# A two-layer transformer on one core: routing of the last expert layer inside the grouped attention's steps, and a causal mask added by one matmul per head

## The chip, the cores and the metric

One core of one Trainium2 chip runs the whole program. The metric is the device time of one execution in microseconds; the kernel before stands by the median of three runs. A profiled execution of it gives the trace that is read here.

Names: TensorE (PE) multiplies matrices, PEld is its loading of weights; VectorE is DVE, ScalarE is ACT, GpSimd is POOL, SyncE (SP) issues most DMAs. Each engine works its own instructions in order and waits on semaphores that the others raise.

## What is computed

Two layers, each an attention and an expert layer behind a layer norm, with residual sums, over 16 sequences of 256 tokens of 256 channels (4096 tokens, 32 tiles of 128):

```python
x = x + lightning_attention(layernorm(x))          # first layer, not touched
x = x + experts_32_top_8(layernorm(x))             # not touched
x = x + grouped_attention(layernorm(x))            # 16 query heads, 4 key heads of 128, rms norm, rotary, causal
h = layernorm(x)                                   # last expert layer
scores = softmax(h @ gate_w.T)                     # 16 experts
topk_w, topk_idx = top_k(scores, 2)
y = sum over the two experts e of topk_w * (silu(h @ g_e) * (h @ u_e)) @ down_e
y = y + swiglu(h @ shared_gate_up) @ shared_down
x = x + y
```

## The kernel before

Every product of full precision is made of three matmuls of a rounded operand ("high", float32r) and its rest ("low"); so an operand is first cast by ScalarE (high) and then subtracted by VectorE (low), or by GpSimd for the large expert weights. Five blocks follow one another, with all engines meeting between two of them: lightning attention, the 32 experts, grouped_phase, route, run_experts, fetch_back (the last three within routed_phase).

**grouped_phase (L1003)** goes through 16 steps `t`, one sequence (two tiles) each, in a loop of 8 turns of two steps. The order on each engine is written out by hand, by a counter `s` over the 16 heads and some more. On TensorE at `s`: transposes of the probabilities of head s-3, scores of head s, at even `s` up to 10 a projection of the q of two later heads, the values of head s-4; after head 11 the first part of the output projection (12 heads are in parts 0 and 1, 4 in part 2); at s = 12 the transposes of the next step's normalised rows, from s = 16 on the next step's projections of k (two) and of the first q (two), then output part 1, the projections of v (two), output part 2. Scores of one head are two products (128 queries with 128 keys, 128 queries with 256) and a mask matmul behind each (L1199: the identity times a tile of -1e30 above the diagonal).

On VectorE at `s`: the maximum of head s (L1443, L1444), the inverse of the sum of head s-1 (L1449), at odd `s` the three products of a rotation (`rotated`: L1423, L1098 twice), at even `s` the sum of the rotation (`rope_sum`, L1430) and the low part of an attention pair (`low_attn`, L1407); the next step's statistics at s = 5, its normalise at s = 9, the output sum `add_part` (L1417) at s = 12, `low_hT` (L1401) at s = 14. On ScalarE: the exponentials (L1313), the division (L1321), the copies of transposed probabilities (L1327) and of raw q and k (L1305), the high parts.

All projections, transposes of rows and output parts ("fills") go in turn to two PSUM banks; `bank_free` lets a fill wait until the fill two before has been read. There are 16 fills a step.

**route (L1541)** runs behind it in 8 steps of four tiles: SyncE loads the stored result again; VectorE takes statistics, GpSimd the inverse deviation, VectorE normalises; TensorE transposes, ScalarE and VectorE make the high and low parts, TensorE computes the 16 logits (L1686); softmax, the two largest (`choose`), a count of earlier picks by matmuls with triangular and all-one matrices (`ranks`), from that the row numbers of each token in a buffer sorted by expert (`place`), and the weights. GpSimd scatters the rows by indirect DMA (L1643). Beside it the expert weights are split: gu by ScalarE and GpSimd in four pieces (L1650), down in two and the shared weights by ScalarE and VectorE (L1888). At the end VectorE makes a table of the 80 blocks (`make_table`, L1840 to L1866) and the places of the results (`find_results`).

**run_experts (L1918)** works 80 blocks of 128 sorted rows, each by its expert's weights from the table; **fetch_back (L2080)** gathers the results, adds the shared expert and stores.

Of the kernel before, what the change touches and what calls it, by code (L numbers as in the profile page):

```python
# [4 lines left out]
F32 = mybir.dt.float32  # L5
F32R = mybir.dt.float32r
# [60 lines left out]
def move_x(sp, steps, tiles, src, dst, xin, results_at, loaded, result_ready, results, stored, behind=None, beside=None):  # L67
# [24 lines left out]
    load(0, 0)  # L92
    store(steps - 1, 1)
    sp.wait_ge(stored, 16 * (steps + 1))
    sp.wait_ge(loaded[0], 16 * (steps // 2 + 1))
# [907 lines left out]
def grouped_phase(nc, banks, w, weights_loaded, weights_value, split_loaded, next_weights, src, dst):  # L1003
# [14 lines left out]
    F_T, F_K, F_Q, F_V, F_OUT = 7, 8, 10, 13, (6, 12, 15)  # L1018
    FILLS = 16
# [6 lines left out]
    with ExitStack() as ctx:  # L1026
# [7 lines left out]
        xout = sb("xout", [P, T, C])  # L1034
# [58 lines left out]

        def rotate(eng, r, d, side):
# [8 lines left out]
        @block.sync  # L1103
        def _(sp):
            move_x(sp, STEPS, T, src, dst, xin, [xout[:], xout[:]], loaded, result_ready, 1, stored, next_weights)

        @block.gpsimd
        def _(pool):
# [26 lines left out]
            with pool.Fori(0, STEPS // 2) as i:  # L1135
                for u in range(2):
                    inverse_deviation(2 * i + u + 1)

        @block.tensor
        def _(pe):  # L1140
            def bank_free(loops, f):

                if loops is None:
                    if f >= 2:
                        pe.wait_ge(*((hT_ready, 1), (raw_ready, 1), (raw_ready, 2), (raw_ready, 3), (raw_ready, 4))[f - 2])
                    return
                k = f - PROLOGUE - 2
                if k == -2:
                    pe.wait_ge(v_ready, 2 * (loops + 1))
                elif k == -1:  # L1150
                    pe.wait_ge(result_ready, loops + 1)
                elif k in F_OUT:
                    pe.wait_ge(part_added, 2 * loops + F_OUT.index(k) + 1)
                elif k < F_T:
                    pe.wait_ge(raw_ready, loops * ROPES + ROPE_PROLOGUE + k + 1)
                elif k == F_T:
                    pe.wait_ge(hT_ready, loops + 2)
                elif k < F_V:
                    pe.wait_ge(raw_ready, loops * ROPES + ROPE_PROLOGUE + k - 1)
                else:  # L1160
                    pe.wait_ge(v_ready, 2 * loops + 3 + k - F_V)

            def transpose_hn(loops, f, n):
                pe.wait_ge(hn_ready, T * (n + 1))
                bank_free(loops, f)
                out = proj_banks[f % 2][:].rearrange("p (k t) -> p k t", k=KT)
# [7 lines left out]
            def project(loops, f, wt, pair):  # L1174

                bank_free(loops, f)
                for c in range(2):
                    ch = 2 * pair + c
                    for k, a, b in products:
                        last = nc.tensor.matmul(proj_banks[f % 2][:, c * TOK:(c + 1) * TOK], wt[a][:, k, ch * HD:(ch + 1) * HD],  # L1180
# [4 lines left out]
            def project_v(loops, f, j):  # L1185
                bank_free(loops, f)
                for k, a, b in products:
                    last = nc.tensor.matmul(proj_banks[f % 2][:], hT[a][:, k, j * P:(j + 1) * P], wv[b][:, k, :],
# [3 lines left out]
            def scores(g, hd):  # L1192
# [3 lines left out]
                for tile, c0, keys in ((0, 0, P), (1, P, TOK)):  # L1196
                    nc.tensor.matmul(s[:, c0:c0 + keys], qh[:, tile * P:(tile + 1) * P], kv[:, 0:keys], start=True, stop=False)  # L1197

                    last = nc.tensor.matmul(s[:, c0 + keys - P:c0 + keys], w["ident_bf"][:], w["masked"][:],  # L1199
                                            start=False, stop=True)  # L1200
# [22 lines left out]
            def project_out(t, part):  # L1223
                f, (first, end) = PROLOGUE + F_OUT[part], PARTS[part]
                pe.wait_ge(attn_copied, t * PAIRS + end + 2)
                bank_free(t, f)
                sums = [(hd, a, b) for hd in range(2 * first, 2 * end) for a, b in HALVES]
                for j in range(T):
                    for hd, a, b in sums:
                        at = (hd % 2) * TOK + j * P  # L1230
                        last = nc.tensor.matmul(proj_banks[f % 2][:, j * C:(j + 1) * C], attn[a][:, hd // 2 % HELD, at:at + P],  # L1231
# [20 lines left out]
            with pe.Fori(0, STEPS // 2) as i:  # L1252
                for u in range(2):
                    t = 2 * i + u
                    for s in range(HQ + 4):
                        if 3 <= s < HQ + 3:
                            transpose_probs(t * HQ + s - 3, s - 3)
                        if s < HQ:
                            if s == 0:
                                pe.wait_ge(roped, t * ROPES + ROPE_PROLOGUE - 1)  # L1260
                            elif s == 2:
                                pe.wait_ge(roped, t * ROPES + ROPE_PROLOGUE)
                            elif s % 2 == 0:
                                pe.wait_ge(roped, t * ROPES + ROPE_PROLOGUE + s // 2 - 1)
                            scores(t * HQ + s, s)
                        if s % 2 == 0 and s // 2 < PAIRS - 2:
                            project(t, PROLOGUE + s // 2, wq, 2 + s // 2)
                        if s == HQ - 4:
                            transpose_hn(t, PROLOGUE + F_T, t + 1)
                        if s == HQ:  # L1270

                            pe.wait_ge(hT_ready, t + 2)
                            project(t, PROLOGUE + F_K, wk, 0)
                        if s == HQ + 1:
                            project(t, PROLOGUE + F_K + 1, wk, 1)
                        if s == HQ + 2:
                            project(t, PROLOGUE + F_Q, wq, 0)
                        if s == HQ + 3:
# [1221 lines left out]
```

## Time and profile before

| | us |
|---|---|
| median of three runs (2788.1 to 2790.2) | 2788.16 |
| profiled execution | 2792.93 |
| its span, first to last instruction | 2791.1 |
| TensorE busy in the span | 2455.4 (88%) |
| VectorE | 1833.3 (66%) |
| ScalarE | 1241.5 (44%) |
| GpSimd | 289.9 (10%) |
| mean granted clock of TensorE | 0.938 |

Matmuls are pipelined and their ends are modelled, so the distance between the starts of two is their price, not the length of one. A row of the timeline gives the start, the duration, the engine, the line and what is written from what; in brackets stands the idle time of the engine before it and what ended it.

### The profile page before, as it was taken

How to read it: one execution, taken by the hardware profiler on the slowest of the kernel's cores; microseconds unless marked ns; L12 is line 12 of the kernel's file. 1: busy time of each engine (PE TensorE's matmuls, PEld its weight loads, DVE VectorE, ACT ScalarE, POOL GpSimd, SP SyncE). 2: the span in 40 equal slices, each digit the busy share in tenths (PEclk: the TensorE clock that was granted, in tenths of full speed). 3: DMA queues.
4: the chain of work that ended last, by engine and by line, in shares of the span. 5: the costliest groups of instructions: out<-in, count | busy, mean ns of one | idle time of the engine just before them, and what ended most of it. 6: DMA issues, size and time to landing. Idle time of an engine off the chain costs nothing. (4 is left out here: it accounts for less than half of the span.)

```text
span 2791.1 us, 51843 instructions
## 1 busy us (share of the span) xinstructions
PE 2455.4 (88%) x17168; PEld 2176.2 (78%) x17168; DVE 1833.3 (66%) x4573; ACT 1241.5 (44%) x3422; POOL 289.9 (10%) x356
## 2 busy tenths in 40 slices
PE   6999499999999999959999999999999973349988
PEld 5777388888888888848888888888888873349977
DVE  5777666556556656557777777677777764466656
ACT  3222333333333333336676666666666651113422
POOL 3111200000000000000000000000000006520044
PEclk9999699999999999979999999999999995569999
DMA  4100804034044040040000000000000023223354
GB/s 186 37 30 23 301 1 155 23 134 155 2 155 155 1 156 16 1 189 9 9 9 9 9 9 9 9 9 9 9 10 16 9 55 123 88 79 124 124 167 150
DMA packets 91170, 193.00 MB, mean 69 GB/s; under 512 B 9548, under 2 KB 31308, under 8 KB 90060
## 3 DMA queue, kind: packets, MB, share of 16 engines
q1 hardware_dynamic: 84771, 172.92, 17.4%
q0 software_dynamic: 6144, 16.79, 1.8%
q8 instruction: 148, 2.42, 0.4%
q14 instruction: 107, 0.87, 0.1%
HBM read 72.23 MB, written 117.44 MB: 68 GB/s over the span
## 5 line engine op out<-in xcount | busy, mean ns | idle before, releaser
L357 ACT CAST f_h_high<-f_gated 128x256 fp32r<-128x256 f32 x384 | 142.6, 407 | 417.5 <-DVE f_gated L529 417.5
L512 DVE TENSOR_TENSOR f_gated<-f_silu,bank 128x512 f32<-128x512 f32 x193 | 132.7, 687 | 289.6 <-PE bank L264 247.2
L1313 ACT ACTIVATE ga_probs<-bank,ga_bias 128x128 f32<-128x128 f32 (+1 forms) x512 | 214.3, 431 | 184.7 <-DVE ga_bias L1444 182.8
L1197 PE MATMUL bank<-ga_kr,ga_q 128*128 128x128 f32 (+1 forms) x1024 | 239.7, 345 | 17.4 <-issue 12.0
L306 PE MATMUL bank<-down_low,f_h_high 128*128 128x256 f32 x768 | 219.0, 285 | 4.9 <-DVE f_h_low L535 4.9
L306 PE MATMUL bank<-f_down_high,f_h_low 128*128 128x256 f32 x768 | 216.5, 282 | 0.0
L306 PE MATMUL bank<-f_down_high,f_h_high 128*128 128x256 f32 x768 | 216.0, 281 | 0.0
L1321 ACT ACTIVATE ga_probs<-ga_probs,ga_rinv 128x128 f32<-128x128 f32 (+1 forms) x512 | 207.6, 466 | 0.0
L1098 DVE TENSOR_TENSOR ga_by_sin<-ga_raw,sin_q 64x512 f32<-64x512 f32 x260 | 178.2, 686 | 8.1
L344 ACT ACTIVATE f_silu<-bank 128x512 f32<-128x512 f32 x193 | 115.1, 596 | 138.6 <-PE bank L264 138.4
L1197 PEld LDWEIGHTS bank<-ga_kr,ga_q 128*128 128x128 f32 x1024 | 156.0, 193 | 24.4 <-issue 19.5
L1207 PE MATMUL bank<-ident,ga_probs 128*128 128x128 f32 x768 | 131.2, 280 | 42.0 <-ACT ga_probs L1321 38.0
L264 PE MATMUL bank<-f_hT_low,f_gate_high 128*128 128x512 f32 x386 | 155.6, 403 | 9.5 <-issue 4.5
L535 DVE TENSOR_TENSOR f_h_low<-f_gated,f_h_high 128x256 fp32r<-128x256 f32 x384 | 146.4, 423 | 26.2
L1231 PE MATMUL bank<-wo_low,ga_attn_high 128*128 128x256 f32 x512 | 147.8, 289 | 15.7 <-ACT ga_raw L1305 13.2
L1180 PE MATMUL bank<-ga_hT_low,ga_wq_high 128*128 128x256 f32 x520 | 158.9, 306 | 2.0 <-DVE wq_low L1412 2.0
L1219 PE MATMUL bank<-ga_probsT,ga_v 128*128 128x256 f32 x512 | 158.6, 392 | 0.0
L306 PEld LDWEIGHTS bank<-down_low,f_h_high 128*128 128x128 f32 x768 | 145.7, 190 | 14.6 <-DVE f_h_low L535 7.3
L264 PE MATMUL bank<-f_hT_high,gate_low 128*128 128x512 f32 x386 | 156.6, 406 | 0.0
L264 PE MATMUL bank<-f_hT_high,up_low 128*128 128x512 f32 x386 | 154.3, 400 | 0.0
L952 DVE TENSOR_TENSOR la_weighted<-bank,la_decay 128x384 f32<-128x384 f32 x256 | 126.0, 549 | 42.8 <-PE bank L788 42.4
L529 DVE TENSOR_TENSOR f_gated<-f_gated,f_by_unit 128x256 f32<-128x256 f32 x384 | 146.1, 422 | 11.2 <-issue 4.7
(337 smaller groups left out, 7424.2 us busy)
## 6 DMA issues: line engine op xcount, KB each, us to landing
rows_by_expert<-zeros SPq DMA_DIRECT2D x8, 9472.0 KB, 28.7
ex_xb<-rows_by_expert SPq DMA_DIRECT2D x80, 128.0 KB, 2.0
results_by_expert<-ex_y SPq DMA_DIRECT2D x80, 128.0 KB, 1.7
gu<-in_gu SPq DMA_DIRECT2D x1, 5632.0 KB, 25.8
f_xin<-x_after SPq DMA_DIRECT2D x9, 512.0 KB, 4.6
ga_xin<-x_after SPq DMA_DIRECT2D x17, 256.0 KB, 3.8
la_xin<-in_x SPq DMA_DIRECT2D x16, 256.0 KB, 2.6
x_after<-la_xout SPq DMA_DIRECT2D x16, 256.0 KB, 2.0
```

Source lines behind the costliest of these rows:

```text
L264: last = nc.tensor.matmul(banks_of[r][0:m], wt[a][:, k, j * P:j * P + m], hT[c][:, b, k, :], start=((k, a, c) == products[0]), stop=((k, a ...
L306: last = nc.tensor.matmul(y_banks[k // 2][:, (k % 2) * C:(k % 2 + 1) * C], h[a][0:m, r, k * P:(k + 1) * P], down[c][0:m, j, :], start=(j = ...
L357: nc.scalar.copy(h[0][0:m, r, at], gated[0:m, r, at]).then_inc(high_h_ready, 1)
L529: nc.vector.tensor_tensor(gated[0:m, r, at], gated[0:m, r, at], by_unit[0:m, u, at], ALU.mult).then_inc(whole_ready, 1)
L535: nc.vector.tensor_tensor(h[1][0:m, r, at], gated[0:m, r, at], h[0][0:m, r, at], ALU.subtract).then_inc(h_ready, 1)
L1098: return eng.tensor_tensor(by_sin[to, r], raw[frm, r], w[f"sin_{side}"][frm].unsqueeze(1).to_broadcast([half, 2, TOK]), ALU.mult)
L1180: last = nc.tensor.matmul(proj_banks[f % 2][:, c * TOK:(c + 1) * TOK], wt[a][:, k, ch * HD:(ch + 1) * HD], hT[b][:, k, :], start=((k, a, b ...
L1197: nc.tensor.matmul(s[:, c0:c0 + keys], qh[:, tile * P:(tile + 1) * P], kv[:, 0:keys], start=True, stop=False)
L1219: nc.tensor.matmul(out, v[:, 0, cols], probsT[:, hd % 2, 0:TOK], start=True, stop=False)
L1231: last = nc.tensor.matmul(proj_banks[f % 2][:, j * C:(j + 1) * C], attn[a][:, hd // 2 % HELD, at:at + P], wo[b][:, hd, :], start=((hd, a, ...
L1313: last = nc.scalar.activation(probs[:, r, c], s[:, c], ACT.Exp, bias=bias[:, r, tile:tile + 1], accum_out=rsum[:, r, tile:tile + 1])
L1321: last = nc.scalar.activation(probs[:, r, cols], probs[:, r, cols], ACT.Identity, scale=rinv[:, r, tile:tile + 1])
```

## The change

The mask: the second product of a head's scores no longer starts a group of its own, and one matmul adds both masks, with a 256-column operand (the mask tile twice) and an output of two stretches of 128 columns, 256 apart.

The routing becomes a class whose tiles live across both blocks and which works two tiles a time. Step t of the grouped attention, for t from 1 to 15, also routes the tiles of step t-1 from `xout`, which is still in SBUF: VectorE's statistics at s = 0, normalise at s = 3, low parts at s = 6 and 8, shift at s = 10, divide at s = 12, largest at s = 13, choose at s = 14, place at s = 16, number and weigh among the tail; TensorE's transposes at s = 5 and 7, logits at s = 9, ranks at s = 15; ScalarE's high parts at s = 5 and 7 and the exponential at s = 11; GpSimd's inverse deviation, and at the end of each step four indirect DMAs and the store of rows. There are 20 fills a step, in an order of their own. Step 0 (no routing) and step 15 (no next step: no projections of k, q and v) stand outside the loop, which has 7 turns.

The block `route` is gone. run_experts begins with the routing of the last two tiles, the table, and the splitting of the weights: gu in 16 pieces (ScalarE, then GpSimd, four of them before the scatter and twelve behind it), down in 16 (eight ahead of the first block, eight in the first eight), the shared weights at block 24 and find_results at block 28.

```diff
 def scores(g, hd):
     for tile, c0, keys in ((0, 0, P), (1, P, TOK)):
-        nc.tensor.matmul(s[:, c0:c0 + keys], ..., start=True, stop=False)
-        last = nc.tensor.matmul(s[:, c0 + keys - P:c0 + keys], w["ident_bf"][:], w["masked"][:], start=False, stop=True)
+        nc.tensor.matmul(s[:, c0:c0 + keys], ..., start=(tile == 0), stop=False, skip_group_check=True)
+    own = s[:, 0:4 * P].rearrange("p (b c) -> p b c", c=2 * P)[:, :, 0:P]
+    last = nc.tensor.matmul(own, w["ident_bf"][:], w["masked"][:], start=False, stop=True, skip_group_check=True)

+FILLS = ("q2", "q3", "q4", "rows0", "q5", "rows1", "q6", "logits", "q7", "out0", "T", "ranks", "k0", "k1", "q0", "q1", "out1",
+         "v0", "v1", "out2")

 # VectorE, step t, n = t - 1
+if routes and s == 0:
+    dve.wait_ge(result_ready, t + 1)
+    routing.statistics(dve, n, xout)
+if routes and s == 3:
+    routing.normalise(dve, n, xout)
+if routes and s in (6, 8):
+    routing.low(dve, n, (s - 6) // 2, bank_of(t, f"rows{(s - 6) // 2}"))
+if routes and s == 10:
+    dve.wait_ge(proj_ready, filled(t, "logits"))
+    routing.shift(dve, n, bank_of(t, "logits"))
...
+if routes and s == 14:
+    routing.choose(dve, n)
+if routes and s == 16:
+    dve.wait_ge(proj_ready, filled(t, "ranks"))
+    routing.place(dve, n, bank_of(t, "ranks"))

 # GpSimd
+routing.inverse_deviation(pool, t - 1)
 inverse_deviation(t + 1)
+routing.scatter(pool, t - 1, sorted_x, rows_of)

 # run_experts, VectorE, ahead of the blocks
+routing.statistics(dve, LAST, xout)
+routing.normalise(dve, LAST, xout)
+for k in range(KT):
+    routing.low(dve, LAST, k, banks[k])
...
+routing.number(dve, LAST)
+make_table()
+routing.weigh(dve, LAST)
+for e in range(E1 // 2):
+    low_down(e)
 low_x(0)

 # run_experts, GpSimd
+routing.inverse_deviation(pool, LAST)
+for e in range(4):
+    low_gu(e)
+routing.scatter(pool, LAST, sorted_x, rows_of)
+for e in range(4, E1):
+    low_gu(e)
```

`scatter` issues four indirect DMAs and one store, and waits for the landing of all. `number` makes the row numbers, `weigh` the two weights of a token; `divide`, `largest` and `choose` are the softmax and the two largest.

## Rows read from the trace of the kernel before

**Rows 1.** Busy time by stretch; length, busy us of PE, PEld, DVE, ACT, POOL, clock, DMA.

```profile
1244.00:2285.60 1041.60, 971.85 (x7040) 882.46 (x7040) 762.03 (x1744) 701.48 (x2279) 47.61 (x112) 1.00 0.03 9
...
2288.70:2484.00 195.30, 61.45 (x320) 56.77 (x320) 103.70 (x428) 30.48 (x34) 98.39 (x84) 0.50 0.33 107
2489.90:2664.00 174.10, 173.19 (x1276) 170.35 (x1276) 108.59 (x319) 69.65 (x239) 0.00 (x0) 0.99 0.38 119
```

**Rows 2.** Timeline of a pair of heads: start us, us, engine, line [idle before].

```profile
1649.72 0.69 DVE L1423 TENSOR_TENSOR ga_by_cos<-ga_raw,cos_q 128x512 f32<-128x512 f32 x1 [0.49 <-ACT ga_raw L1305]
...
1653.57 0.37 ACT L1313 ACTIVATE ga_probs<-bank,ga_bias 128x128 f32<-128x128 f32 x1 [1.15 <-DVE ga_bias L1444]
...
1655.22 0.55 PE L1207 MATMUL bank<-ident,ga_probs 128*128 128x128 f32 x3 [0.84 <-ACT ga_probs L1321]
```

**Rows 3.** Timeline: the routing stage's first DMA and the experts' first gate_up matmul.

```profile
2288.74 0.81 SPq L1618 DMA_DIRECT2D ro_xin<-x_after  x2
...
2489.93 0.66 PE L1979 MATMUL bank<-gu_low,ex_hT_high 128*128 x1 [0.44 <-issue]
```

**Rows 4.** Timeline of VectorE and GpSimd: normalise alone, and operations beside long GpSimd ones.

```profile
2399.79 1.38 DVE L1765 TENSOR_SCALAR ro_rows<-ro_xin,ro_mv,ro_rstd 128x256 f32<-128x256 f32 x4 [3.80 <-DMA rows_by_expert<-ro_rows,idx]
...
2304.00 6.12 POOL L1650 TENSOR_TENSOR gu_low<-gu,gu_high 128x2816 fp32r<-128x2816 f32 x1
...
2306.41 4.82 DVE L1765 TENSOR_SCALAR ro_rows<-ro_xin,ro_mv,ro_rstd 128x256 f32<-128x256 f32 x4
...
323.93 6.71 POOL L217 TENSOR_TENSOR down_low<-down,f_down_high 128x3072 fp32r<-128x3072 f32 x1 [2.00 <-ACT f_down_high L328]
323.99 6.70 DVE L434 TENSOR_TENSOR f_cum<-f_cum 128x24 f32<-128x24 f32 x1
```

**Rows 5.** Timeline of TensorE: the first and the last of 24 logit matmuls.

```profile
2452.35 0.38 PE L1686 MATMUL bank<-router_low,ro_hT_high 128*128 128x16 f32 x1 [7.96 <-DVE ro_hT_low L1774]
...
2457.28 0.36 PE L1686 MATMUL bank<-ro_router_high,ro_hT_high 128*128 128x16 f32 x1
```

**Rows 6.** Timeline of VectorE: first and last of a four-tile step, sum to weights.

```profile
2401.09 0.21 DVE L1784 TENSOR_REDUCE ro_rsum<-ro_expd 128x4 f32<-128x64 f32 x1
...
2406.72 0.22 DVE L1831 TENSOR_REDUCE weights<-ro_comb 128x4 f32<-128x64 f32 x1
```

**Rows 7.** Timeline of VectorE: first and last of the table; half of down_low.

```profile
2466.40 0.17 DVE L1840 TENSOR_TENSOR ro_count<-ro_next_slot,first_slot 128x16 f32<-128x16 f32 x1
...
2475.80 0.20 DVE L1866 TENSOR_SCALAR table<-ro_expert 128x80 int32<-128x80 f32 x1
...
2421.95 4.42 DVE L1888 TENSOR_TENSOR down_low<-down,down_high 88x4096 fp32r<-88x4096 f32 x1
```

**Rows 8.** Timeline of VectorE around the start of a step.

```profile
1634.00 0.69 DVE L1417 TENSOR_TENSOR ga_xout<-bank,ga_xout 128x512 f32<-128x512 f32 x1 [2.15 <-PE bank L1231]
...
1638.79 0.29 DVE L1443 TENSOR_REDUCE ga_bias<-bank 128x1 f32<-128x128 f32 x1 [1.68 <-PE bank L1199]
```

**Rows 9.** Timeline: scores of head 15 on TensorE, low_hT on VectorE.

```profile
1676.93 0.39 PE L1197 MATMUL bank<-ga_kr,ga_q 128*128 128x128 f32 x2
...
1677.99 0.86 DVE L1401 SCALAR_TENSOR_TENSOR ga_hT_low<-bank,ln_weight,ga_hT_high 128x256 fp32r<-128x256 f32 x2
```

**Rows 10.** Timeline of TensorE: 128-column score passes and the mask behind them, two heads.

```profile
1508.09 0.39 PE L1197 MATMUL bank<-ga_kr,ga_q 128*128 128x128 f32 x2
1508.31 0.22 PE L1199 MATMUL bank<-masked,ident_bf 128*128 128x128 bf16 x1
...
1508.91 0.44 PE L1197 MATMUL bank<-ga_kr,ga_q 128*128 128x128 f32 x2
1509.19 0.22 PE L1199 MATMUL bank<-masked,ident_bf 128*128 128x128 bf16 x1
```

**Rows 11.** Timeline of a step's tail: output projection on TensorE, its sum on VectorE.

```profile
1689.26 0.39 PE L1231 MATMUL bank<-wo_low,ga_attn_high 128*128 128x256 f32 x1 [0.83 <-ACT ga_raw L1305]
...
1694.37 0.69 DVE L1417 TENSOR_TENSOR ga_xout<-bank,ga_xout 128x512 f32<-128x512 f32 x1
```

More of the change, by code:

```diff
@@ L1375, in _ @@
+                    step(2 * i + u + 1)
+            step(STEPS - 1, more=False)
         @block.vector
@@ L1506, in routed_phase @@
-def routed_phase(nc, banks, w, w_loaded, w_value, down_loaded, shared_loaded, held, src, dst, rows_of, sorted_x, sorted_y, load_rest):
-    T = 4
-    TOK = T * P
-    STEPS = NT // T
-    idx, result_at, weights, table = held["idx"], held["result_at"], held["weights"], held["table"]
-    gu_raw, gu_low, down_raw, down_low = w["gu"], w["gu_low"], w["down"], w["down_low"]
+            routing.begin(dve)
+            step(0, 0, 0, routes=False)
+            with dve.Fori(0, (STEPS - 2) // 2) as i:
+                for u in (1, 0):
+                    step(2 * i + 2 - u, u, i + 1)
@@ L1515, in routed_phase @@
+            step(STEPS - 1, 1, STEPS // 2, more=False)
+def routed_phase(nc, banks, w, routing, xout, down_loaded, shared_loaded, held, src, dst, rows_of, sorted_x, sorted_y, load_rest):
+    result_at, table = held["result_at"], held["table"]
     names = "shared_gate", "shared_up", "shared_down"
@@ L1918, in run_experts @@
[L1918 removed]
+        with ExitStack() as ctx:
+            run_experts(nc, sb_in(ctx, "ex"), sem_in(ctx, "ex"), ctx, banks, w, routing, xout, down_loaded, shared_loaded, names,
+                        shared_high, table, result_at, sorted_x, sorted_y, rows_of, load_rest)
+        with ExitStack() as ctx:
+            fetch_back(nc, sb_in(ctx, "fb"), sem_in(ctx, "fb"), ctx, banks, w, shared, result_at, routing.weights, src, dst, rows_of,
+                       sorted_y, 4, NT // 4)
@@ L1919, in run_experts @@
+def run_experts(nc, sb, sem, ctx, banks, w, routing, xout, down_loaded, shared_loaded, names, shared_high, table, result_at,
+                sorted_x, sorted_y, rows_of, load_rest):
     RING, LAG = 4, 8
     D = HALF1
+    LAST = NT // routing.T - 1
+    SHARED_AT = E1 + 8
+    gu = sb("gu_high", [P, E1, KT, GU1], F32R), w["gu_low"]
+    down = sb("down_high", [P, E1, 2, C], F32R), w["down_low"]
+    scratch = sb("scratch", [P, NT * K1 * E1])
+    count, count_blocks, ends, shorter = (sb(name, [P, E1]) for name in ("count", "count_blocks", "ends", "shorter"))
+    expert, begin = sb("expert", [P, BLOCKS]), sb("begin", [P, BLOCKS])
+    moved = sb("moved", [P, NT * K1])
@@ new lines, in low_down @@
+        def low_down(e):
+            dve.wait_ge(down_high_ready, e + 1)
+            nc.vector.tensor_tensor(down[1][0:D, e], w["down"][0:D, e], down[0][0:D, e], ALU.subtract).then_inc(down_split, 1)
+        routing.statistics(dve, LAST, xout)
+        routing.normalise(dve, LAST, xout)
+        for k in range(KT):
+            routing.low(dve, LAST, k, banks[k])
+        dve.wait_ge(logits_ready, 1)
+        routing.shift(dve, LAST, banks[2])
+        routing.divide(dve, LAST)
+        routing.largest(dve)
@@ L2067, in _ @@
+        routing.choose(dve, LAST)
+        dve.wait_ge(ranks_ready, 1)
+        routing.place(dve, LAST, banks[3])
+        routing.number(dve, LAST)
+        make_table()
+        routing.weigh(dve, LAST)
+        for e in range(E1 // 2):
+            low_down(e)
         low_x(0)
@@ L2069, in _ @@
         for i in range(BLOCKS + 2):
+            if i < E1 // 2:
+                low_down(E1 // 2 + i)
+            if i == SHARED_AT:
+                for k, (name, high) in enumerate(zip(names, shared_high)):
+                    dve.wait_ge(shared_high_ready, k + 1)
+                    chain.add(nc.vector.tensor_tensor(w[f"{name}_low"][:], w[name][:], high[:], ALU.subtract))
+            if i == SHARED_AT + 4:
+                find_results()
             if i < BLOCKS:
```

1043 lines of the change are left out of this document (525 added, 518 removed).

## The prediction

> **What bounds the kernel now.** I read the stages first [rows 1]. The grouped attention takes 1041.6 us of the 2791.1 us span with TensorE busy for 971.9 of them at the full clock. The routing stage behind it takes 195.3 us with TensorE busy for 61.5, VectorE for 103.7 and GpSimd for 98.4, at a granted clock of 0.50: no engine is full, a chain of short steps is. The expert stage takes 174.1 us with TensorE busy for 173.2. The change takes work from the stage that is latency, and puts it into the one that is full.
>
> Then one step of the grouped stage. A sixteenth of its row is 65.1 us a step, with VectorE busy for 47.6, TensorE for 60.7, ScalarE for 43.8 [rows 1]. VectorE's 17 us look like room, but the timeline of a pair of heads shows a ring: VectorE's rotation waits 0.49 for ScalarE's copy of q, ScalarE's exponential waits 1.15 for VectorE's maximum, TensorE's transposes wait 0.84 for ScalarE's division [rows 2]. An operation that VectorE runs behind a rotation lengthens that ring one for one; one that falls into the 0.5 us wait is free.
>
> **The routing stage goes.** From its first DMA to the first gate_up matmul of an expert lie 2489.93 - 2288.74 = 201.2 us [rows 3]. In its place stands the routing of the last two tiles, ahead of the experts, in series:
> - statistics 1.1, GpSimd's inverse deviation 1.7, normalise 0.7: 3.5 (normalise is half of the 1.38 of four tiles [rows 4]; the other two are estimates by the like steps ahead of it).
> - Transposes, high and low parts: 2.2. Logits: the matmuls of a four-tile step stand 0.215 us apart (24 between 2452.35 and 2457.28, clock 0.50) [rows 5], so 12 take 2.6, and 0.35 until VectorE sees them.
> - From the maximum to the row numbers: 5.2. A four-tile step needs 5.85 us on VectorE from the sum to the last weight [rows 6]; numbers come before the weights.
> - The table: 2466.40 to 2476.00 = 9.6 before [rows 7], with one clamp and four extra instructions from the split into halves 10.7.
> - Weights 1.2, then eight pieces of down_low, 4.42 / 8 = 0.55 each [rows 7], with gaps 4.7; then low_x and the first matmul 0.9. The load of x behind the table (about 4.5) lies beside these.
> Together 32 us.
>
> **A lock comes on top.** GpSimd now makes gu_low in 16 pieces of 6.12 / 4 = 1.53 us [rows 4]. VectorE's four normalisations issued beside such a piece took 4.82 instead of 1.38, and a two-tile operation on 24 elements, both inputs in SBUF, that issued 0.06 behind a GpSimd instruction of 6.71 lasted 6.70 [rows 4]. The first four pieces follow the inverse deviation directly, so normalise meets two: +3. The other twelve start some 8 us behind the row numbers (four indirect DMAs of about 1.3 and their landing) and lie on the end of the table, the weights and the first five down_low pieces. The next piece is always ready, so each of VectorE's 12 operations there that read SBUF only can meet a new one. Bounds: one wait, 1.5, to twelve, 18.4; I take 13, near the upper end, since both rows show waits for the whole piece. The Trainium skill (SBUF — State Buffer, Who interferes with whom) says that of VectorE's tensor_tensor only one with two SBUF inputs contends with GpSimd, and that whichever is second blocks fully; the row of the 24 elements agrees. By that rule the two engines alternate, and its sum is 16 for this term in place of 13.
> The lead-in is then 32 + 3 + 13 = 48, and the removal is worth 201.2 - 48 = **153 us** (from 147 to 168).
>
> **Fourteen steps carry a routing step** (1 to 14; step 0 has none, 15 is apart). Followed along one step:
> - Statistics fall into VectorE's 1.68 us wait ahead of the second maximum [rows 8]: free. Normalise, 0.7, stands behind a rotation: +0.7 on the ring. The two low parts (0.43 each: half of the 0.86 of low_hT, same shape [rows 9]) and shift (0.45) stand in front of a rotation, in its 0.5 us wait: about free; if that wait is gone, 1.3 in all. ScalarE's second high part pushes an exponential by 0.3.
> - TensorE gets four transposes and 12 logit matmuls; at half of 0.215 they take 16 x 0.107 = 1.7. With two banks for 20 fills, each fill waits for the reader of the last but one: the second row transpose waits for the first low part, 0.45 beyond the idle time that is there.
> - The mask: the two 128-column score passes take 0.22 us to the mask where a full-precision product stands before them, 0.28 where a mask does [rows 10]. One mask of 256 columns has the columns of two, and one such return is saved: 0.06 per head, 0.7 in the first twelve. No row has a strided output. Bounds over 256 heads: a gain of 15 us, to a loss of 28 if its columns took double time (0.11 per head); I take the gain, as nothing in the 0.06 pitch of a mask depends on where it writes.
> - At the first output projection TensorE is so behind by about 2.2: ring and matmuls overlap, they don't add fully.
> - Head 15: TensorE's rank matmuls wait for the picks. Scores of head 15 start at 1676.93 and take about 1; low_hT ends at 1678.85 [rows 9]; before it VectorE now also ran divide (0.75) and part of largest, and after it choose takes 0.75 up to the picks: some 1.8 us that TensorE waits, with attend, transposes and the k projection queued behind it, and 0.3 for the four matmuls.
> - The second k projection needs the bank that the ranks hold until place has read them, behind low_attn of pair 5: 1.1, part of it there anyway.
> - The tail: TensorE's second output projection already waits 0.83 for a copy that waits for VectorE, and VectorE runs from the k rotations to the second part (1694.37) without a pause [rows 11], so number (six small operations, 1.0) delays that part and, behind it, the second v projection. Weigh (1.2) fits into VectorE's 2.15 us wait before the step's last sum [rows 8].
> Sum per step: 2.2 + 1.8 + 0.3 + number 1.0 + 0.2 left of place = **5.5**, from 3 to 8; 14 x 5.5 = **+77**. The scatter and the store of rows go to GpSimd's queue behind the next step's inverse deviation, and ahead of the following one; some 9 us, begun at number, end before the next step's statistics (about 10 us later).
>
> **The rest.** Step 15 drops the k, q and v projections and rotations of a step that doesn't exist: -5 against today's last step, net of its routing. Step 0: -0.5. The experts get eight high/low pairs of down in their first blocks (VectorE is busy for 108.6 / 80 = 1.4 of 174.1 / 80 = 2.2 us a block [rows 1]; 0.6 more brings it near), the shared weights (2.7 on VectorE) and find_results (4.0, of which some 3 show): **+7**, from 2 to 12. A loop of 7 turns between two separate steps against 8 turns: 0, within 4. The load of gu that ScalarE now awaits is issued 32 us ahead of the first scores: nothing.
>
> **Sum:** -153 + 77 - 5 - 0.5 + 7 = -74.5. The profiled execution is 2792.93 us (span 2791.1 and 1.8 around it), 4.8 above the median of 2788.16; 2792.9 - 74.5 = 2718.4 for it, **2713.7 against the median**.
>
> **Rivals.**
> 1. Routing hides fully: steps cost TensorE's 1.7 + 0.3 less the mask's 0.9, about 1.1: 15 us for 77: 2652. For it: VectorE's 17 us of idle time. Against: the ring. Chance 0.10.
> 2. No lock: the lead-in is 35 at most, 2698 to 2701. For it: each row shows one wait, and none shows a second piece met behind it. Against: both waits lasted as long as the piece [rows 4]. 0.18.
> 3. The strided mask costs double: 0.11 for a gain of 0.06, 256 heads, 43 less what waits hide: 2740. 0.05.
> 4. All that VectorE gets is serial: 5 us from sum to weights (5.85 for four tiles [rows 6]; the operations are short) and 3 for the rest, with TensorE's 2 in full: 10 a step, 140: 2777. 0.06.
> 5. **Slower:** the two fill banks become the bound. If rows, logits, ranks and k each wait until VectorE, by then a pair of heads late, has read the bank, four times half of the 5.5 us from a rotation to the transposes behind it [rows 2] and TensorE's own 2 make 13 a step, 182: 2819. It decides from (153 + 5.5 - 7) / 14 = 10.8 us a step on. Against: these readers stand at most one head behind TensorE today. 0.04.
> 6. The change doesn't take the steps off: if the scatter's landing held up the next step's normalise, GpSimd's wait would show there; the 9 us end in time, 0.01, near rival 5.
>
> **Numbers.** The forecast holds 0.56, from 2690 to 2745. With rivals 2 and 3 and some of 1 and 4 the range is 2662 to 2762. A measurement of this kernel can tell 0.2% (5.6 us) from no change. Faster: all but rivals 5 and 6 and a little of 4, 0.93; within 0.2%: 0.02; slower 0.05.
>
> **What would show it.** Steps of about 70 us with 1.5 to 2 us of TensorE idle before the rank matmuls; 45 to 50 us from the last step's result to the first gate_up matmul, with down_low pieces of 2 us beside GpSimd's; experts of 181 us. Steps under 67 make rival 1 right, over 75 rivals 4 or 5; low pieces of 0.6 beside GpSimd's make rival 2 right; mask matmuls followed 0.2 us later make rival 3 right.

## The result and the profile after

The changed kernel takes **2692.18 us** (median of four runs, 2689.03 to 2701.14) beside 2788.13 for the kernel before on the same chip: a ratio of **0.966**, with a 95% interval from 0.9636 to 0.9684. Forecast were 2713.7 and a range from 2662 to 2762; the forecast's own range was 2690 to 2745. The profiled execution took 2690.73 with a span of 2689.1, 102.0 below the span before.

First the stages, in the order of [rows 1]: the grouped attention with the routing in its steps, the stretch from its last sum to the first gate_up matmul, and the experts. Columns are length, busy us (and count) of PE, PEld, DVE, ACT, POOL, granted clock, DMA share, GB/s.

```profile
1244.00:2331.70 1087.70, 969.55 (x7011) 877.69 (x7010) 840.00 (x2286) 702.42 (x2307) 128.42 (x210) 0.99 0.06 19
2331.70:2381.90 50.20, 5.53 (x25) 4.15 (x25) 36.54 (x67) 18.75 (x31) 29.92 (x20) 0.52 0.46 117
2381.90:2561.20 179.30, 175.15 (x1276) 170.13 (x1276) 121.52 (x336) 74.36 (x248) 6.87 (x4) 0.99 0.36 113
```

VectorE has 78 us more work in the first stage than in [rows 1] and TensorE, for all its new matmuls, 2.3 less; the stage is 46 longer. So it is waits that grew, not TensorE's work, and they can be listed. The next two fences are the same view of both kernels, over the 14 steps from the end of step 0 to the end of step 14 (before 1310.9 to 2222.3, after 1307.8 to 2273.1): what TensorE waited for, in total, times, longest.

Before:

```profile
PE bank L1207 <- ACT ga_probs L1321: 33.0, 35, 1.4
PE bank L1197 <- issue: 12.0, 7, 1.9
PE bank L1231 <- ACT ga_raw L1305: 11.5, 14, 0.8
PE bank L1231 <- DVE ga_attn_low L1407: 2.1, 13, 0.2
PE bank L1207 <- DVE ga_hT_low L1401: 1.9, 7, 0.3
```

After:

```profile
PE bank L1472 <- ACT ga_probs L1607: 37.7, 54, 1.4
PE bank L1169 <- DVE ro_chosen_bf L1159: 23.4, 14, 1.7
PE bank L1101 <- DVE ro_hT_low L1109: 15.0, 14, 1.1
PE bank L1461 <- issue: 12.9, 6, 2.6
PE bank L1452 <- DVE x_attended L1711: 10.9, 14, 0.8
PE bank L1444 <- DVE ro_next_slot L1187: 6.5, 10, 0.7
```

The stretch grew from 911.4 to 965.3 us, by 53.9, and the listed waits from 60.5 to 106.4, by 45.9; where the other 8.0 lie, the list does not show. Three lines are new in name and place: the rank matmuls wait for the picks (1.67 in each step), the second row transposes for the first low part (1.07), the second k projection for the place step (0.65, in ten steps). The 0.83 of [rows 11], output part 1 waiting for raw q, is gone, and 0.78 ahead of the second v projection stands in its place.

The stretch between the two stages, of after (timeline of VectorE, GpSimd and TensorE; start, duration):

```profile
2331.02 0.69 DVE L1711 TENSOR_TENSOR x_attended<-bank,x_attended 128x512 f32<-128x512 f32 x1 [2.43 <-PE bank L1496]
2337.76 0.75 DVE L1076 BATCH_NORM_STATS2 ro_stats<-x_attended 128x6 f32<-128x256 f32 x2 [6.05 <-PEq L1258]
2340.14 3.33 POOL L1932 TENSOR_TENSOR gu_low<-gu,ex_gu_high 128x704 fp32r<-128x704 f32 x2
2340.31 3.32 DVE L1095 TENSOR_SCALAR ro_rows<-x_attended,ro_mv,ro_rstd 128x256 f32<-128x256 f32 x2 [1.40 <-POOL ro_rstd L1089]
...
2364.67 18.27 POOL L1932 TENSOR_TENSOR gu_low<-gu,ex_gu_high 128x704 fp32r<-128x704 f32 x9 [4.66 <-DMA rows_by_expert<-ro_rows,ro_idx]
2364.90 16.49 DVE L2140 TENSOR_TENSOR down_low<-down,ex_down_high 88x512 fp32r<-88x512 f32 x8
2381.87 0.66 PE L1959 MATMUL bank<-gu_low,ex_hT_high 128*128 x1 [13.02 <-DVE ex_hT_low L2059]
```

From the last sum (its end, 2331.71) to the first gate_up matmul lie 50.2 us. Before, the same stretch went from the end of this sum,

```profile
2285.60 0.69 DVE L1417 TENSOR_TENSOR ga_xout<-bank,ga_xout 128x512 f32<-128x512 f32 x1 [2.15 <-PE bank L1231]
```

to 2489.93 [rows 3]: 203.6 us. The 16.49 us for eight pieces of down_low, 2.07 each, and the 3.32 for two normalisations are the suspects for a lock, since GpSimd's gu_low lies beside both.

Put together, of the span: the stretch to the experts -153.5 (203.6 - 50.2), steps 1 to 14 +53.9, step 15 -5.4 (64.0 to 58.6), everything up to the end of step 0 -3.1 (1310.9 to 1307.8), the experts +5.4 (174.0 to 179.3), the rest +0.7: -102.0.

### The profile page after: what moved, and what is told of

It is laid out like the page before. It is cut to its first block and busy times, and to the rows that moved or that the text cites. A ratio compares the mean times of both kernels' runs of the same rounds, so it can differ in the third digit from the quotient of the medians.

```text
span 2689.1 us, 51961 instructions
## 1 busy us (share of the span) xinstructions
PE 2396.3 (89%) x16848; PEld 2116.9 (79%) x16848; DVE 1857.1 (69%) x4774; ACT 1236.0 (46%) x3455; POOL 309.3 (12%) x393
## 5 line engine op out<-in xcount | busy, mean ns | idle before, releaser
L1461 PE MATMUL bank<-ga_kr,ga_q 128*128 128x128 f32 (+1 forms) x1024 | 211.5, 330 | 18.0 <-issue 12.9
L265 PE MATMUL bank<-f_hT_high,f_gate_high 128*128 128x512 f32 x386 | 153.0, 396 | 0.0
L1461 PEld LDWEIGHTS bank<-ga_kr,ga_q 128*128 128x128 f32 x1024 | 135.6, 193 | 21.8 <-issue 14.3
```

The source lines that it names most:

```text
L265: last = nc.tensor.matmul(banks_of[r][0:m], wt[a][:, k, j * P:j * P + m], hT[c][:, b, k, :], start=((k, a, c) == products[0]), stop=((k, a ...
```

## The experiments

The end of step 0 lies between 1300 and 1310 us in the traces below, though nothing ahead of it differs; totals carry these few us, so the verdicts rest on lengths within a trace. Two are used: "a step" is the length from last sum to last sum of a step that has no turn of the loop ahead of it (the loop runs two steps a turn; the other step is mostly 2 to 5 us longer), and "the lead-in" is the stretch from the last sum of the stage to the first gate_up matmul.

| kernel | median, us | ratio to before (95%) | a step | mean of steps 1 to 14 | lead-in |
|---|---|---|---|---|---|
| before | 2788 | 1 | 64.0 | 65.10 | 203.6 |
| changed | 2692.18 | 0.966 (0.9636 to 0.9684) | 67.6 | 68.95 | 50.2 |
| mask_alone | 2786.31 | 0.9991 (0.9982 to 1.0) | 63.8 | 64.80 | 203.4 |
| two_masks | 2702.02 | 0.9682 (0.9669 to 0.9696) | 68.1 | 69.82 | 48.9 |
| lock_apart | 2675.42 | 0.9602 (0.9588 to 0.9616) | 67.6 | 68.92 | 38.5 |
| normalise_twice | 2698.58 | 0.9682 (0.9665 to 0.9698) | 68.2 | 69.90 | 48.6 |
| normalise_in_gap | 2672.41 | 0.9601 (0.9581 to 0.962) | 66.9 | 68.19 | 48.9 |
| row_low_early | 2697.09 | 0.968 (0.9664 to 0.9696) | 67.9 | 69.51 | 48.9 |
| picks_early | 2674.8 | 0.959 (0.9576 to 0.9604) | 66.7 | 68.16 | 50.1 |
| picks_place_early | 2680.47 | 0.9617 (0.9601 to 0.9633) | 66.5 | 68.28 | 48.9 |
| number_late | 2689.12 | 0.9657 (0.9639 to 0.9676) | 67.4 | 68.72 | 53.1 |
| all_moved | 2649.73 | 0.9507 (0.9489 to 0.9525) | 65.6 | 66.77 | 40.7 |
| all_and_stats | 2642.19 | 0.9481 (0.9468 to 0.9494) | 64.9 | 66.14 | 40.7 |
| last_number_early | 2637.45 | 0.9467 (0.945 to 0.9484) | 64.9 | 66.11 | 36.5 |

**The lock (lock_apart).** The changed kernel with one wait more on GpSimd:

```diff
 routing.scatter(pool, LAST, sorted_x, rows_of)
+pool.wait_ge(down_split, E1 // 2)
 for e in range(4, E1):
     low_gu(e)
```

> The changed kernel with GpSimd's last twelve pieces of gu_low held until VectorE has made its first eight pieces of down_low. Theory of the lock: the eight pieces take 0.55 us each instead of 2.07, the first expert matmul starts 12 us earlier (38 us behind the last sum instead of 50), the total falls by 12: 2680. Theory without a lock: the pieces are as long by themselves, the start stays and the total is 2692. Third: the lock goes, but the gate and up matmuls of the blocks from 4 on wait for pieces of gu_low that now come later: -12 and up to 6 back, 2680 to 2686.

The same part of VectorE's and TensorE's timeline, of lock_apart:

```profile
2356.77 4.90 DVE L2141 TENSOR_TENSOR down_low<-down,ex_down_high 88x512 fp32r<-88x512 f32 x8
2361.60 0.74 DVE L2060 TENSOR_TENSOR ex_hT_low<-bank,ex_hT_high 128x256 fp32r<-128x256 f32 x2
2362.16 0.66 PE L1960 MATMUL bank<-gu_low,ex_hT_high 128*128 x1 [1.52 <-DVE ex_hT_low L2060]
```

The same eight operations take 4.90 in place of 16.49, and the lead-in is 11.6 shorter: the theory of the lock. The lock's own size moves, though: eight kernels of the table have this order there; in the changed kernel and picks_early the eight operations take 16.4 to 16.5, in the other six 15.2, and that is the 1.3 between the lead-ins of 50.2 and 48.9. One of the six, number_late:

```profile
2361.96 15.20 DVE L2140 TENSOR_TENSOR down_low<-down,ex_down_high 88x512 fp32r<-88x512 f32 x8
```

So the wait is worth 10.3 to 11.6. The experts (180.6 against 179.3) lost at most 1.3 by the later pieces, so the third reading does not hold. The span fell by 20.0 (2689.1 to 2669.1); 7.6 of that lie ahead of the end of step 0 and have nothing to do with the edit.

**The mask (mask_alone, two_masks).** The change of the mask put into the kernel before, by the lines of the diff that touch `scores` and `masked`; and the changed kernel with the two mask matmuls of before.

> The kernel before with the change of the mask alone: one mask matmul of 256 columns with a strided output for two of 128. Theory of the prediction: 0.06 us saved per head wherever TensorE sets the pace, at most 256 x 0.06 = 15 us: about 2773 to 2780. Theory of the ledger: TensorE's waits in a step grew by 3.4 us and its routing matmuls by 2.0, yet the step grew by 3.85 only, so the mask must give back about 1.5 us a step, 24 us: about 2764. Rival: a strided output costs double per column, 28 us more: 2816; or the ring of the pair sets the pace and nothing moves: 2788.

Two neighbouring heads of mask_alone on TensorE, and the 14 steps of before and of mask_alone as windows (before is the first of them):

```profile
1501.18 0.82 PE L1197 MATMUL bank<-ga_kr,ga_q 128*128 128x128 f32 x4
1501.84 0.27 PE L1201 MATMUL bank<-masked,ident_bf 128*128 128x256 bf16 x1
1501.94 0.82 PE L1197 MATMUL bank<-ga_kr,ga_q 128*128 128x128 f32 x4
```

```profile
1310.90:2222.30 911.40, 848.89 (x6163) 770.88 (x6162) 667.37 (x1526) 614.92 (x1995) 41.66 (x98) 1.00 0.03 10
```

```profile
1304.30:2211.50 907.20, 829.95 (x5939) 748.42 (x5938) 667.08 (x1527) 614.04 (x1995) 41.66 (x98) 1.00 0.03 10
```

From head to head it is 0.76 us (1501.18 to 1501.94), where [rows 10] have 0.82 (1508.09 to 1508.91): the price of 0.06 a head was right, and the strided output costs nothing that shows. TensorE is busy 18.9 us less, yet the stretch is only 4.2 shorter, because the waits for the divided probabilities took most of it:

```profile
PE bank L1208 <- ACT ga_probs L1322: 42.3, 55, 1.4
```

42.3 in place of 33.0. So the rival of the ring is nearer than both of my theories: 0.2 a step, and of the whole 2.5 us, which the interval (0.9982 to 1.0) barely tells from nothing.

> The changed kernel with the two masks of before. If the mask gives 0.06 us a head, at most 15 us more than 2692, that is 2700 to 2707, and steps of 66 to 71 instead of 65.1; if the mask gives 1.5 us a step as the ledger of waits says, 2714; if the ring hides it, 2692.

Undone in the changed kernel, the mask costs 0.5 a step (68.1 against 67.6), and 0.87 in the mean of the 14 steps, with more stretches at half clock (nine against five; below). The total is about 10 higher, though the two intervals overlap. So in the changed kernel the single mask is worth some 7 to 12 us by the steps of these two traces, near the 0.7 a step of the forecast; why more than in the kernel before was not tried.

**The ring (normalise_twice, normalise_in_gap).** A second normalise behind the rotation, and the one normalise moved ahead of it:

```diff
 # normalise_twice
 if routes and s == 3:
+    routing.normalise_again(dve, n, xout)   # the same two operations, into hT_low
     routing.normalise(dve, n, xout)
```

```diff
 # normalise_in_gap, VectorE, step
+if routes and s == 3:
+    routing.normalise(dve, n, xout)
 if s % 2 == 1 and s // 2 < PAIRS - 2:
     rotated(t, ROPE_PROLOGUE + s // 2)
-if routes and s == 3:
-    routing.normalise(dve, n, xout)
```

> The changed kernel with VectorE's normalise of the routing done twice in each of the 15 steps that route (the first time into a tile that is written over later): 0.7 us more of VectorE's time behind a rotation. Theory of the ring: one for one, a step grows by 0.7, the total by 10: about 2702. Rival, VectorE's 17 us of idle time take it: steps as long as in the changed kernel (67.6 and 70.2), 2692.

> The changed kernel with the routing's normalise put ahead of the rotation at place 3 of a step, where VectorE waits 1.13 us for ScalarE's copy of q, instead of behind it. GpSimd's inverse deviation is there 3.8 us earlier. Theory of the ring: 0.7 us behind a rotation becomes 0.7 in an idle time, each of 14 steps is 0.65 shorter (67.0 in place of 67.6), 9 us in all: 2683. Rival: the operation isn't what the ring waits for, steps stay: 2692.

What TensorE waited for the divided probabilities in the 14 steps, first in normalise_twice, then in normalise_in_gap (37.7 in the changed kernel):

```profile
PE bank L1479 <- ACT ga_probs L1614: 45.5, 53, 1.4
```

```profile
PE bank L1472 <- ACT ga_probs L1607: 29.7, 30, 1.4
```

Doubled, the operation makes a step 0.65 longer (67.6 to 68.2); moved into the idle time, 0.7 shorter (66.9). 0.7 us of VectorE behind a rotation is 0.7 us of the step, and the same 0.7 ahead of it is nothing: the theory of the ring, from both sides. (The 67.6, 68.2 and 66.9 are steps without a stretch at half clock.) The total of normalise_twice rose by 6.4 where 10 were expected; that of normalise_in_gap fell by 19.8 where 9 were (its step 0 ended 6.9 earlier, unrelated; the 14 steps are 10.6 shorter).

**The fill bank (row_low_early).**

```diff
+if routes and s == 5:
+    routing.low(dve, n, 0, bank_of(t, "rows0"))
 if more and s == STATS:
     statistics(t + 1, 1 - u, before)
-if routes and s in (6, 8):
-    routing.low(dve, n, (s - 6) // 2, bank_of(t, f"rows{(s - 6) // 2}"))
+if routes and s == 8:
+    routing.low(dve, n, 1, bank_of(t, "rows1"))
```

> The changed kernel with the first low part of the transposed rows moved from place 6 to place 5 of a step, ahead of the statistics of the next step; it is what TensorE's second row transposes wait 1.07 us for. Theory of the fill bank: the wait goes, 0.6 to 1.07 us a step, 8 to 15 in all: 2677 to 2684. Rival, the ring: the maximum of head 6 comes 0.33 us later, the following transposes wait instead, 0 to 3 us in all: 2689 to 2692.

The line of L1101 (15.0 us) is gone from the waits, and this one has grown from 37.7:

```profile
PE bank L1472 <- ACT ga_probs L1607: 53.7, 66, 1.4
```

16 us more there, and a step is 0.3 longer, not shorter: the rival. The 1.07 us at the second row transposes were hardly a cost of the bank; without them TensorE waits as long for the ring. The edit also puts 0.43 us of VectorE's time behind a rotation, which by the theory of the ring costs that much, so some 0.1 a step may have been the bank's: an estimate, the two were not tried apart.

**The rank matmuls (picks_early, picks_place_early).**

```diff
+if routes and s == 14:
+    routing.choose(dve, n)
+if routes and s == 16:                       # picks_place_early only
+    dve.wait_ge(proj_ready, filled(t, "ranks"))
+    routing.place(dve, n, bank_of(t, "ranks"))
 if s >= 6 and s % 2 == 0:
     low_attn(t, (s - 6) // 2)
 ...
-if routes and s == 14:
-    routing.choose(dve, n)
-if routes and s == 16: ...
```

> The changed kernel with the choice of the two experts (choose) put ahead of the low part of attention at place 14 of a step, into VectorE's idle 1.37 us. Theory of the wait: the 1.67 us that TensorE waits ahead of the rank matmuls in each of 14 steps (0.89 in the last) go, and with them the five stretches of 3.41 us in which the granted clock was 0.50 behind that wait: -24 to -31 us, 2661 to 2668. Rival: TensorE then waits at the next place, for the low part of the transposed rows ahead of the k projection or for the place step: -5 to -10, 2682 to 2687.

TensorE no longer waits for the picks, but the second k projection now waits for place in every step, for 1.20:

```profile
PE bank L1444 <- DVE ro_next_slot L1187: 16.7, 14, 1.2
```

A step is 0.9 shorter, not 1.7, the 14 steps 11 us; four stretches at half clock are left of five. Neither theory holds in full: half of the wait was the step's, half went to the next wait. (The total fell by 17.4, between the two forecasts.)

> The kernel with the choice moved ahead, and the place step too put ahead of the low part of attention at place 16, since TensorE's second k projection waited 1.20 us for it in each step. Theory that TensorE's waits add up: 1.2 us a step less, 17 us below that kernel's 2675: 2658. Theory of VectorE's tail: from the first k rotation to the second part of the sum VectorE runs without a pause, so TensorE only waits longer ahead of the second v projection (1.8 us instead of 0.78) and no more than 0.3 a step is won, 4 us: about 2671.

In picks_place_early that wait is gone too, and these stand in the list:

```profile
PE bank L1452 <- DVE x_attended L1711: 12.4, 14, 0.9
PE bank L1496 <- ACT ga_raw L1591: 11.5, 14, 0.8
```

The 0.83 ahead of output part 1 that [rows 11] show is back, and the wait at the second v projection has grown from 0.78 to 0.88: a step gains 0.24 more. The total did not follow: 2680.47 is 5.7 above picks_early, where 4 below was the lower of the two expected gains. (The mean of the 14 steps, 68.28, is not below that of picks_early, 68.16, either; one step behind a turn of the loop is 72.8 long here, with half the clock for 6.8 us. What else made the total longer stays open.) By the step it is the theory of VectorE's tail, with its 1.8 us of waiting in two places: from the first k rotation on VectorE is the slower, and TensorE earlier mostly means TensorE waiting.

**The numbering (number_late).**

```diff
 rotated(t, ROPE_PROLOGUE + PAIRS)
-if routes:
-    routing.number(dve, n)
 ...
 add_part(t, 1, xout[:]).then_inc(part_added, 1)
+if routes:
+    routing.number(dve, n)
```

> The changed kernel with the numbering of rows put behind the second part of the sum, instead of ahead of it (1.0 us of VectorE's time). Theory of VectorE's tail, the term of 1.0 in the prediction: TensorE's wait of 0.78 ahead of the second v projection goes, 0.8 to 1.0 us a step, 11 to 14 in all: 2678 to 2681. Rival: number cost nothing, since the step's total in the changed kernel left no room for it; the wait moves to the last output projection or to the step's start: 2692.

The wait at the second v projection is gone, and half of it stands at output part 2, which now waits for VectorE's copy of v:

```profile
PE bank L1496 <- DVE ga_v L1732: 7.0, 14, 0.5
```

A step is 0.24 shorter; the total, 3 us lower where 11 to 14 were expected, can't be told from that of the changed kernel. And the end of the stage changed, which neither theory named; VectorE's last sum and the first statistics behind it:

```profile
2323.89 0.69 DVE L1711 TENSOR_TENSOR x_attended<-bank,x_attended 128x512 f32<-128x512 f32 x1 [2.43 <-PE bank L1496]
2334.84 0.75 DVE L1076 BATCH_NORM_STATS2 ro_stats<-x_attended 128x6 f32<-128x256 f32 x2 [10.27 <-PEq L1258]
```

The idle time there is 10.27 in place of 6.05: 4.2 us of the gain are given back ahead of the experts (the lead-in grew by 2.9, since the eight down_low pieces took 15.2 here).

**All together (all_moved, all_and_stats, last_number_early).** The moves of normalise, choose, place and number, GpSimd's pieces held behind both normalise and the first eight pieces of down_low; then the next step's statistics, too, ahead of the rotation at s = 5; then the numbering of the last step back where the changed kernel has it (`if routes and not more` ahead of the sum, `if routes and more` behind it).

> The changed kernel with the five moves together: normalise into the idle time, choice and place ahead of the low parts of attention, numbering behind the second part of the sum, and GpSimd's pieces of gu_low held until normalise and the first eight pieces of down_low are done. Theory, the moves add: -0.65 and -1.04 a step from the single moves, up to -0.8 more since numbering now stands in VectorE's tail alone, 14 steps, -24 to -35; ahead of the experts -11.6 and -2.6 (normalise 0.7 instead of 3.3): 2643 to 2654. Rival, each move hands its time to the next wait: -8 for the steps and -12 ahead of the experts: 2672.

A step is 2.0 shorter, the sum of the single moves (0.7 + 0.9 + 0.24 + 0.24 = 2.1): the moves add. GpSimd and VectorE of all_moved where the lock had lain on normalise:

```profile
2314.40 0.73 DVE L1095 TENSOR_SCALAR ro_rows<-x_attended,ro_mv,ro_rstd 128x256 f32<-128x256 f32 x2 [1.39 <-POOL ro_rstd L1089]
2315.21 1.67 POOL L1932 TENSOR_TENSOR gu_low<-gu,ex_gu_high 128x704 fp32r<-128x704 f32 x1 [0.97 <-DVE ro_rows L1095]
```

0.73 for 3.32: 2.6 us. Some 0.5 of it comes back at once, because the pieces, now later, lie beside VectorE's divide, which took 0.19 in the changed kernel:

```profile
2321.12 0.72 DVE L1140 TENSOR_TENSOR ro_probs<-ro_expd,ro_rinv 128x32 f32<-128x32 f32 x1
```

The lead-in is 40.7, where 50.2 - 11.6 - 2.6 = 36.0 were expected.

> The same with the statistics of the next step's rows (1.15 us at place 5, of the kernel before too) put ahead of the rotation there, into an idle time of 1.13 us. Theory of the ring: 0.7 to 1.1 us a step less than with the five moves, 10 to 15 in all: 2630 to 2642. Rival: the ring is by then held by ScalarE or TensorE and the step gains 0.2 or less: within 3 of the five moves.

0.7 a step (65.6 to 64.9), the lower end of the theory of the ring; the total falls by 7.5.

> The same kernel as all_and_stats, but the last step numbers its rows where the changed kernel does, ahead of the second part of the sum; steps 1 to 14 number behind it. Theory: the scatter that follows the numbering is what the end of the stage then waits for on GpSimd (the first statistics of the last two tiles start 10.26 us behind the last sum in the kernels that number late, 6.05 in those that don't), so 4.2 us come back ahead of the experts, 36.5 in place of 40.7, and the steps stay at 64.9: 2638. Rival: that later start comes from the store of the last rows or from the change of loops and stays: 2642.

```profile
2294.54 0.75 DVE L1076 BATCH_NORM_STATS2 ro_stats<-x_attended 128x6 f32<-128x256 f32 x2 [6.05 <-PEq L1258]
```

6.05 again, and a lead-in of 36.5: the theory. In all twelve kernels with the routing in the steps these statistics start 9.1 to 9.3 us behind the issue of GpSimd's last store of rows, whether that is issued 3.0 ahead of the last sum's end or 1.0 behind it: so in the changed kernel, too, it is GpSimd's queue that this start waits for. With 2637.45 us and a ratio of **0.9467 (0.945 to 0.9484)** this kernel beats both; a step that routes is 0.9 longer than one of the kernel before that doesn't (64.9 to 64.0), where the changed kernel had 3.6; the moved statistics, though, would help the kernel before as well.

## Why the prediction was right, and where its sizes were off

**The removal** was forecast at 153 us and is 153.5. Inside it two errors cancel. The work itself, from the first statistics to the first gate_up matmul, took 44.1 (2337.76 to 2381.87) and not 48 (the terms listed for the 32 in it add up to 31.4); but it begins 6.05 us behind the last sum, where before the stage's first DMA came 2.45 behind it [rows 3], and that difference of 3.6 was in no term. That the two nearly cancel, and the 153 comes out to half a microsecond, is luck. number_late and last_number_early show that what GpSimd still has to scatter holds up this point.

**The lock** was forecast at 16 (3 on normalise, 13 on what follows the row numbers) and measured 12 to 14: by all_moved 2.6, of which about 2 reach the row numbers, and by lock_apart 10.3 to 11.6. The mechanism was right, the place only in part: I had it lie on the table's end, the weights and five pieces; GpSimd's scatter waited 4.66 us for its landing, so the pieces met VectorE only from the last weight on, and all eight down_low pieces paid. The Trainium skill (SBUF — State Buffer, Who interferes with whom) says that a VectorE tensor_tensor with two SBUF inputs contends with a GpSimd instruction that reads SBUF. The trace agrees: down_low takes 1.9 to 2.1 beside such pieces and 0.61 without, while ex_hT_low, with one input in PSUM, takes 0.74 for two in both kernels. The 16 that the prediction works out by that rule for the pieces behind the row numbers is further off than its 13: fewer of VectorE's operations met a piece.

**The steps** are the mis-sized term: +3.85 in place of +5.5, 53.9 us for 77. These 23 us are most of the 27.5 by which the change of the span (-102.0) came out below the forecast of -74.5. By its parts:
- First twelve heads: 2.2 forecast; TensorE reaches output part 0 1.3 later in step 7 (1753.23 - 1722.52 = 30.71 us behind the step's first maximum, 1729.95 - 1700.50 = 29.45 before). Normalise was right to the tenth (0.7 forecast, 0.65 and 0.7 measured). What I added on top of it, the bank's 0.45 and TensorE's own matmuls, is for the greater part not there: row_low_early shows that a wait at the row transposes mostly stands in place of a wait at the next probabilities.
- Picks: a wait of 1.8 was forecast, and 1.67 stands in the trace. But its worth is 0.9, as picks_early shows, because the tail behind it is VectorE's.
- Numbering: 1.0 forecast; taking it out of the way gives 0.24 (number_late). I had delayed output part 1 by it and left the 0.83 of [rows 11] standing; TensorE came so late from the picks that this wait vanished, and 0.78 at the second v projection only took its place.
- Place: 0.2 forecast, 0.65 in ten of the 14 steps. The rank matmuls: 0.3 forecast, 0.1 in step 7 (1767.08 to 1767.18).

As TensorE's time in the changed kernel the five terms are then 1.3, 1.7, 0.1, -0.05 (0.78 for 0.83) and 0.46, together 3.5, beside the 3.6 by which a step grew. Two of them carry the error: the first twelve heads, 0.9 too much, and number, 1.0 too much.

So the step that failed is the sum "2.2 + 1.8 + 0.3 + number 1.0 + 0.2": it adds waits that lie one behind the other on TensorE as if nothing else set the pace between them. I wrote that ring and matmuls overlap and took it into account ahead of output part 0 only.

**The mask** was priced rightly per head (0.06) and worth 0.2 a step where the ring has room to take it back, 0.5 to 0.9 in the changed kernel; the strided output that might have cost double (rival 3) costs nothing.

**The rest:** step 15 -5.4 for -5, the experts +5.4 for +7; step 0 can't be judged, since its end moves by several us between runs. **The rivals:** full hiding (1) and all serial (4) are both out, at 1.1 and 10 a step; no lock (2) is out by lock_apart; a strided mask at double cost (3) by mask_alone; the fill banks (5): all waits for one (1.07, 0.46 in the mean, 0.78) make 2.3 a step, and taking them away singly gave 0.24 at most, far from the 10.8 at which the change would have lost; the scatter's landing (6) held up nothing inside the steps: in each of the 14 GpSimd's inverse deviation waited for VectorE's statistics, and VectorE's normalise never for GpSimd. The measured 2692 lies 2 above the lower end of the forecast's own range, 2690 to 2745.

## What to carry to other kernels

Where engines run a ring, an operation costs its full length behind the operation that feeds the ring and nothing ahead of it, as long as it fits into the idle time there: so read from the timeline which side of the wait it falls on before adding it up (0.7 us, or none, by one line's place). A new wait on the next engine is worth what is left of it after the next wait behind it has shrunk: take the list of waits of a stretch as one account, and before trusting a term ask which line of it would grow if this one went. And where VectorE and GpSimd both subtract from SBUF, order them one after the other ahead of a start that everybody waits for.

## What the runs showed of the hardware that was not expected

TensorE's granted clock fell in the middle of steps in which it is busy for nine tenths of the time. In step 7 of the changed kernel, the windows ahead of, in and behind that fall:

```profile
1763.00:1767.40 4.40, 2.06 (x16) 1.46 (x16) 2.96 (x15) 3.77 (x13) 0.00 (x0) 1.00 0.01 2
1767.40:1770.80 3.40, 3.40 (x16) 3.23 (x16) 1.11 (x5) 2.97 (x10) 0.00 (x0) 0.50 0.02 5
1770.80:1774.20 3.40, 3.40 (x27) 3.29 (x27) 2.31 (x7) 1.76 (x5) 0.00 (x0) 1.00 0.00 0
```

TensorE had been busy for 2.06 of 4.40 us, the wait of 1.67 for the picks among it; then the clock was 0.50 (1.2 GHz) for 3.4 us and full (2.4 GHz) again. The start of the rank matmuls, and matmuls of the k projection at either level:

```profile
1767.08 0.18 PE L1169 MATMUL bank<-ro_chosen_bf,earlier 128*128 128x32 bf16 x1 [1.67 <-DVE ro_chosen_bf L1159]
...
1769.92 0.41 PE L1444 MATMUL bank<-ga_hT_high,wk_low 128*128 128x256 f32 x1
1770.13 0.41 PE L1444 MATMUL bank<-ga_hT_high,ga_wk_high 128*128 128x256 f32 x1
...
1771.03 0.28 PE L1444 MATMUL bank<-ga_hT_high,wk_low 128*128 128x256 f32 x1
1771.14 0.28 PE L1444 MATMUL bank<-ga_hT_high,ga_wk_high 128*128 128x256 f32 x1
```

They start 0.21 apart in it and 0.11 to 0.12 behind it. All 14 steps have the same wait, and five have such a stretch: steps 3, 4, 7 and 8 behind the wait for the picks, step 11 at its start, behind a turn of the loop. Steps 4 and 8 are 68.3 us long where their like are 67.6, so one there costs 0.7; at a step's start it costs more (in lock_apart steps 5, 9 and 13, which have one, are 71.4 to 71.8, their like 69.6 to 69.9). All five cost some 4 to 5, an estimate from these, and a small part of the 53.9. The slower kernels have more of them (nine in two_masks, normalise_twice and row_low_early), the fastest three one each in the steps, the kernel before one.

That idle time brings them on fits: in all fourteen traces every such stretch in steps 1 to 14 begins within 1.6 us of the end of one of two idle times of TensorE, the 1.6 to 1.7 for the picks or the 1.8 to 3.4 at a turn of the loop. picks_early took the wait for the picks away, and none of its four stretches stands there any more; all four are at a turn, as this one in step 5:

```profile
1580.32 1.44 PE L1461 MATMUL bank<-ga_kr,ga_q 128*128 128x128 f32 x4 [1.88 <-issue]
...
1580.58:1583.99 3.41, 3.41 (x16) 3.05 (x16) 1.53 (x6) 0.91 (x4) 0.10 (x1) 0.50 0.42 121
```

Why some of these equal waits bring one on and others don't stays open: lock_apart, whose 14 steps run the same instructions as those of the changed kernel, has three, none of them behind the picks.
